# Head stacks of two of four batches made on chip instead of through DRAM

**Profiler page.** The page is one execution under the profiler, slowest core; times in us unless marked ns, Lnnn a source line. Parts: engine busy times, 40 slices in busy tenths (PEclk is TensorE's granted clock), DMA queues, the critical chain, the costliest instruction groups (busy, mean ns, idle before and its releaser), DMA issues. The chain is left out here.

```text
span 794.1 us, 12779 instructions
## 1 busy us (share of the span) xinstructions
PE 670.3 (84%) x4418; PEld 531.6 (67%) x4454; DVE 445.7 (56%) x971; ACT 279.7 (35%) x639; POOL 190.8 (24%) x226
## 2 busy tenths in 40 slices
PE   6579897675688999998998998488988699999993
PEld 5346554454366889887887887255555588888882
DVE  1243576667766554654653564333562367777777
ACT  3023644743415351550460442012344422222220
POOL 4011001211102340540450432111210123343421
PEclk9579998798799999999999999655998989999997
DMA  6996700000000100110110001863530001111101
GB/s 195 209 302 165 180 16 1 8 27 1 0 1 1 28 17 28 38 35 1 37 39 0 1 2 47 211 142 80 121 81 3 0 10 51 40 59 40 40 20 53
DMA packets 36892, 46.23 MB, mean 58 GB/s; under 512 B 4336, under 2 KB 28784, under 8 KB 36848
## 3 DMA queue, kind: packets, MB, share of 16 engines
q1 hardware_dynamic: 36336, 45.52, 21.5%
q10 hardware_dynamic: 512, 0.13, 0.1%
HBM read 31.81 MB, written 13.63 MB: 57 GB/s over the span
## 5 line engine op out<-in xcount | busy, mean ns | idle before, releaser
L1547 DVE TENSOR_REDUCE nmx<-pS 128x4 f32<-128x1024 f32 (+1 forms) x48 | 58.7, 1224 | 110.0 <-PE pS L520 109.9
L1278 ACT ACTIVATE pbuf<-pTO 128x1024 f32<-128x1024 f32 x48 | 49.1, 1023 | 110.5 <-PE pTO L540 110.4
L1121 POOL TENSOR_TENSOR pbuf<-pbuf,rinv 128x512 f32<-128x512 f32 x48 | 49.9, 1040 | 150.2 <-DVE rinv L1590 150.2
L1268 ACT ACTIVATE pbuf<-pS,nmax 128x128 f32<-128x128 f32 (+1 forms) x128 | 52.3, 417 | 92.5 <-DVE nmax L1584 92.4
L1127 POOL TENSOR_TENSOR rstd<-veps,mhalf 128x2 f32<-128x2 f32 x24 | 16.7, 697 | 209.7 <-DVE veps L1612 209.7
L1385 ACT ACTIVATE sg<-pS 128x512 f32<-128x512 f32 x34 | 20.3, 597 | 103.6 <-PE pTO L733 52.2
L920 PEld LDWEIGHTS pG<-wr,hid 128*128 128x128 f32 x408 | 53.3, 191 | 5.0 <-issue 2.5
L1960 DVE SCALAR_TENSOR_TENSOR X<-pG,cwe,X 128x256 f32<-128x256 f32 x136 | 56.2, 476 | 0.0
L920 PE MATMUL pG<-wr,hid 128*128 128x256 f32 x408 | 54.4, 283 | 2.2 <-DVE X L1960 2.2
L873 PE MATMUL pG<-stk,qr 128*128 128x512 f32 x192 | 51.5, 407 | 5.3 <-DVE prT L1763 3.2
L733 PE MATMUL pS<-XTr,wr 128*128 128x512 f32 x204 | 54.2, 402 | 0.0
(11 more groups left out here) (200 smaller groups left out, 1419.1 us busy)
## 6 DMA issues: line engine op xcount, KB each, us to landing
stk<-qk_stacks SPq DMA_DIRECT2D x64, 192.0 KB, 4.6
wqkv<-in_wexp SPq DMA_DIRECT2D x17, 384.0 KB, 3.0
qk_stacks<-kr SPq DMA_DIRECT2D x8, 512.0 KB, 4.6
qk_stacks<-qr SPq DMA_DIRECT2D x8, 512.0 KB, 4.1
ww<-in_wwide SPq DMA_DIRECT2D x8, 512.0 KB, 3.6
qk_stacks<-kr SPq DMA_DIRECT2D x8, 256.0 KB, 3.3
qk_stacks<-qr SPq DMA_DIRECT2D x8, 256.0 KB, 2.6
X<-in_x SPq DMA_DIRECT2D x4, 256.0 KB, 2.8
```

What stands on the lines that cost most here:

```text
L1121: pool.tensor_tensor(v, v, rinv[:, u % N_P, 0:n].unsqueeze(2).broadcast_to(list(v.shape)), ALU.mult).then_inc(normed.sem, 1)
L1268: e = act.activation(dst[:, h, :], src[:, h, :], ACT.Exp, bias=nmax[:, u % N_P, h:h + 1], accum_out=rsum[:, u % N_P, h:h + 1])
L1278: act.activation(pexp[:, n % N_E, :, :], pTT[:, :, :], ACT.Exp).then_inc(n_exp.sem, 1)
L1547: dve.reduce_max(dst, pSS[:, :, :].rearrange("p e (h k) -> p e h k", h=4 if kind == "first" else 2), AX.X, negate=True).then_inc(n_max.sem, 1)
```

**Timings so far.**

- median of 3 runs: 798.35 us (793.94 to 803.98)
- the profiled execution's own time: 796.11 us
- its span: 794.1 us
- TensorE (PE) busy: 670.3 us, 84%
- VectorE (DVE) busy: 445.7 us, 56%
- ScalarE (ACT) busy: 279.7 us, 35%
- GpSimd (POOL) busy: 190.8 us, 24%
- DMA: 46.23 MB, of them the loads of `stk` 64 x 192 KB

**Computes.**

```python
def _L0_attn_ref(x, Wqkv, bqkv, Wout, bout):          # sublayer 0
    q, k, v = jnp.split(jnp.einsum('bsh,oh->bso', x, Wqkv) + bqkv, 3, axis=-1)
    q, k, v = (a.reshape(B, S, 16, 16).transpose(0, 2, 1, 3) for a in (q, k, v))
    scores = jnp.einsum('bhqd,bhkd->bhqk', q, k) * 16 ** -0.5
    attn = jax.nn.softmax(jnp.where(causal, -jnp.inf, scores), axis=-1)
    out = jnp.einsum('bhqk,bhkd->bhqd', attn, v).transpose(0, 2, 1, 3).reshape(B, S, D)
    return jnp.einsum('bsh,oh->bso', out, Wout) + bout

def _L1_xattn_ref(q, latent_kv, Wq, Wkv_expand, Wout):  # sublayer 4
    qp = q @ Wq.T
    k, v = jnp.split(latent_kv @ Wkv_expand.T, 2, axis=-1)
    ...                                               # the same causal attention of 16 heads
    return out @ Wout.T

x = _layernorm(x + _L0_attn_ref(x, ...))
x = _layernorm(x + _L0_xattn_ref(x, ctx_512, ...))
x = _layernorm(x + _L0_ffn_ref(x, ...))
x = _layernorm(x + _L1_attn_ref(x, ...))              # wide: 16 query heads of 128 in 4 groups
x = _layernorm(x + _L1_xattn_ref(x, ctx_512, ...))
x = _layernorm(x + _L1_ffn_ref(x, ...))               # 16 experts and a shared one
```

**Patch.** For batches 0 and 1 of both narrow sublayers the stacks no longer go through DRAM. TensorE multiplies `kr` and `qr` with 0/1 patterns (`rows`, made once by VectorE), four channel groups times two parts, 512 columns each; ScalarE copies the key stacks out of PSUM and adds 1 in the row of ones (`one_row`), VectorE copies the query stacks. The DMA of the row of ones goes. Batches 2 and 3 keep `store_stacks` and `load_stacks`.

```diff
+        DIRECT = (0, 1)
+        COPIES = {"q": ((0, 2), (1,)), "k": ((0, 1), (2,))}
+        def of_channels(b, w, c):
+            return stk[:, slot(b), w, :, :].rearrange("p (m c) s -> p m c s", m=2)[:, :, c, :]
+        def stores(sub):
+            return BATCHES_AT[sub] // B + 1
...
             def max_scores(sub, b, j):
                 half, kind = S_KINDS[j]
-                if j % 3 == 0:
-                    pe.wait_ge(stacked[slot(b)][half], 64 * (slot_uses(sub, b) + 1))
+                if j % 3 == 0 and b in DIRECT:
+                    for which in ("k", "q"):
+                        for j4 in range(4):
+                            result(pe, "rows", sub, b, which, j4)
+                elif j % 3 == 0:
+                    pe.wait_ge(stacked[slot(b)][half], 64 * stores(sub))
...
+            def replicate(sub, b, which):
+                n = BATCHES_AT[sub] + b
+                pe.wait_ge(qk_low, 2 * n + (1 if which == "k" else 2))
+                if n == 0 and which == "k":
+                    pe.wait_ge(rows_made, 4)
+                src = kr if which == "k" else qr
+                for c in range(4):
+                    bank, g = take("rows", sub, b, which, c)
+                    for part in range(2):
+                        a = pe.matmul(bank[:, :].rearrange("p (m s) -> p m s", m=2),
+                                      rows[32 * c:32 * c + 32, 1 if which == "k" else 0, part, :],
+                                      src[32 * c:32 * c + 32, b % 2, :, part, :], start=part == 0, stop=part == 1)
+                    a.then_inc(gfull[g], 1)
...
                     if o == -9:
                         project(sub, b, "q")
+                    for at, which in ((-7, "k"), (-6, "q")):
+                        if o == at and b in DIRECT:
+                            replicate(sub, b, which)
...
-                        if o == -6:
+                        if o == -6 and b not in DIRECT:
                             store_stacks(sub, b)
-                        if o == -5 and b < 2:
-                            load_stacks(sub, b, 0)
-                            load_stacks(sub, b, 1)
...
+            def key_rows(sub, b):
+                if sub == 4:
+                    if b == 0:
+                        act.wait_ge(w_used, G)
+                    else:
+                        for batch in range(B):
+                            wide_full(act, "last", G - 1, "out", batch)
+                elif b == 0:
+                    act.wait_ge(rows_made, 4)
+                for c in range(4):
+                    bank, n = full(act, "rows", sub, b, "k", c)
+                    act.activation(of_channels(b, 1, c), bank[:, :].rearrange("p (m s) -> p m s", m=2), ACT.Identity,
+                                   bias=one_row[:, 0:1]).then_inc(gread[n], 1)
...
                         queries_or_keys(sub, b, "q")
+                    if o == -7 and b in DIRECT:
+                        key_rows(sub, b)
...
+            dve.wait_ge(consts, 2)
+            dve.tensor_reduce(fold[:, :], ident[:, :].rearrange("p (j c) -> p c j", j=4), AX.X, ALU.add).then_inc(rows_made, 1)
+            dve.tensor_tensor(one_row[:, :], ident[:, KQ:KT], ident[:, 64 + KQ:64 + KT], ALU.add).then_inc(rows_made, 1)
+            dve.memset(rows[:, :, :, :].bitcast(F32), 0.0).then_inc(rows_made, 1)
+            dve.wait_ge(rows_made, 3)
+            for w, which in enumerate(("q", "k")):
+                for part in range(2):
+                    v = rows[:, w, part, :].rearrange("p (e r) -> p e r", e=2)[:, :, 0:KQ].rearrange("p e (d x) -> p e d x", x=3)
+                    for x in COPIES[which][part]:
+                        a = dve.tensor_copy(v[:, :, :, x], fold[:, :].rearrange("p (e d) -> p e d", e=2))
+            a.then_inc(rows_made, 1)
+            def query_rows(sub, b):
+                if sub == 4 and b == 1:
+                    for batch in range(B):
+                        wide_full(dve, "last", G - 1, "out", batch)
+                for c in range(4):
+                    bank, n = full(dve, "rows", sub, b, "q", c)
+                    dve.tensor_copy(of_channels(b, 0, c),
+                                    bank[:, :].rearrange("p (m s) -> p m s", m=2)).then_inc(gread[n], 1)
...
                         copy_xT(b, "xT", sub, b)
+                    if o == -4 and b in DIRECT:
+                        query_rows(sub, b)
```

More of the change, by code:

```diff
@@ L129, in build @@
         mT = sb("mT", [NH, 2, P], F32R)
-        ones = sb("ones", [NH, P], F32R)
+        fold = sb("fold", [P, 32])
+        rows = sb("rows", [P, 2, 2, P], F32R)
+        one_row = sb("one_row", [P, 1])
         ou = sb("ou", [P, 512])
@@ L234, in build @@
         consts = sem("consts")
-        ones_set = [sem(f"stack{r}_ones_set") for r in range(2)]
+        rows_made = sem("row_patterns")
         vn_zeroed = sem("values_zeroed")
@@ L792, in stream @@
                         if sub == 0 and s == 0:
-                            pe.wait_ge(consts, 10)
+                            pe.wait_ge(consts, 9)
                         if sub == 4 and s == 0:
@@ L957, in store_stacks @@
                              qr[:, b % 2, :, :, :].bitcast(F32).rearrange("p m x s -> p m (x s)")).then_inc(q_out[b % 2], 16)
[L959 to L964, removed]
             def load_stacks(sub, b, half):
                 n = BATCHES_AT[sub] + b
[L969 to L979, removed]
+                sp.wait_ge(n_turn.sem, n_turn.done(pair_at(sub, b - 2, 3 * half + 2)))
                 if half == 0:
-                    sp.wait_ge(k_out[b % 2], 32 * slot_uses(sub, b) + 32)
-                    sp.wait_ge(q_out[b % 2], 32 * slot_uses(sub, b) + 32)
+                    sp.wait_ge(k_out[b % 2], 32 * stores(sub))
+                    sp.wait_ge(q_out[b % 2], 32 * stores(sub))
                 prs = slice(4 * half, 4 * half + 4)
@@ L993, in stream @@
                     for b, o in early(s):
-                        if o == -6:
+                        if o == -6 and b not in DIRECT:
                             store_stacks(sub, b)
-                        if o == -5 and b < 2:
-                            load_stacks(sub, b, 0)
-                            load_stacks(sub, b, 1)
                     for b, o in tasks(sub, s):
                         for half in range(2):
-                            if o == 6 * half - 5 and b >= 2:
+                            if o == 6 * half - 5 and b not in DIRECT:
                                 load_stacks(sub, b, half)
@@ L1028, in _ @@
             load(bv[:, :], t["bv"].partition_broadcast(P), "bv")
-            for b in range(2):
-                ones_row(b)
             for b in range(2, B):
@@ L1110, in _ @@
             pool.wait_ge(consts, 7)
-            pool.memset(ones[:, :].bitcast(F32), 1.0).then_inc(consts, 1)
-            pool.wait_ge(consts, 8)
             pool.memset(mhalf[:, :], -0.5).then_inc(consts, 1)
@@ L1311, in queries_or_keys @@
                     act.wait_ge(w_used, G)
-                if slot_uses(sub, b) > 0:
-                    act.wait_ge((q_out if which == "q" else k_out)[b % 2], 32 * slot_uses(sub, b))
+                if b not in DIRECT:
+                    for c in range(4):
+                        full(act, "rows", sub, b - 2, which, c)
+                elif sub == 4:
+                    act.wait_ge((q_out if which == "q" else k_out)[b % 2], 32 * stores(0))
                 if n > 0:
@@ L1428, in background @@
                         for w in range(2):
-                            act.wait_ge(q_out[w], 32 * (B // 2))
-                            act.wait_ge(k_out[w], 32 * (B // 2))
+                            act.wait_ge(q_out[w], 32 * stores(0))
+                            act.wait_ge(k_out[w], 32 * stores(0))
                     high_piece(W_PIECES[s - 53], w_hi)
@@ L1934, in _ @@
                 dve.wait_ge(e_step, 4)
-                dve.wait_ge(consts, 10)
+                dve.wait_ge(consts, 9)
                 for q in range(TOPK):
```

**Outcome.** Change in run time: +0.74%.

| | before | after |
|---|---|---|
| median of 20 runs each | 804.29 us (790.72 to 808.33) | 804.18 us (797.79 to 809.92) |
| ratio | | 1.0074 (95% interval 1.0039 to 1.0108) |
| span of the profiled execution | 794.1 us | 803.6 us |
| TensorE busy | 670.3 us | 695.5 us |
| DMA | 46.23 MB | 33.60 MB |

By the ratio the kernel became a little slower. The ratio is taken over undisturbed executions alone, which leaves out far more runs of the kernel before than of the changed one (in a second comparison 11 of 23 against none of 12), while over all runs the two medians are level.

What follows compares the result with a forecast made beforehand. TensorE's wait for batch 0's stack from DRAM was taken as the bound where the change acts; +9.6 us at the first scores, -5 for the clock and -1 for DMA gave about +4: 802 us, range 789 to 813.

Steps and rivals of the forecast that it cites:

- Both waits for DRAM go: Before the first scores of both narrow sublayers: TensorE's waits of 9.24 and 6.29 us for batch 0's stack vanish, 15.5 us.
- The patterns add 12.6 us to each sublayer: On TensorE ahead of batch 0's first scores: four stretches of 8 matmuls at 0.393 us, 3.14 us each, 12.6 us together.
- The copies keep pace with the matmuls and three banks hide most of it: PSUM copies of 0.69 us, shared by ScalarE and VectorE, match two matmuls of 0.79 us; three banks hide most.
- The first scores start 3.3 and 6.3 us later: First and second narrow sublayer: first scores start near 28.0 and 512.3 us, 3.3 and 6.3 us later, +9.6 us.
- Some 2 to 3 us a sublayer come back: First score pairs and perhaps a projection run at the upper clock after a busy TensorE: 2 to 3 us a sublayer.
- Less DMA gives up to 1 us: Less DMA traffic was claimed to return up to 1 us, entered as -1 in the sum.
- The strongest way to the other side: Clock holds through both sublayers' first steps, saving some 6 us each, and freed DMA ends row-maximum waits: 790 us; faster by over 2%, 0.06.
- the price of the patterns: Net delay of the first scores over both narrow sublayers from patterns replacing the DRAM waits: +9.6 us.
- the return: Time expected back after the patterns: 5 us from the upper clock and 1 us from less DMA.

**Why the prediction was right, and where its steps were wrong.**

The forecast was +4 us, or +0.5%, with no change beyond 2% as the likeliest verdict; measured was a ratio of 1.0074 (1.0039 to 1.0108), 1.0053 (1.0014 to 1.0093) in a second comparison, and medians of 804.29 us before and 804.18 us after. The range held it. That the forecast time of 802 us lies so near is in part luck: it was 798.35 us plus 4, from three runs of the kernel before, whose median over 20 runs was 804.29.

The main cause is the one that was forecast, and the timelines show it: the patterns of batch 1 stand in TensorE's order ahead of batch 0's first scores, and together with those of batch 0 they keep TensorE from the scores for longer than the DRAM trip did (four stretches of 10.7 us in all in the first sublayer and 9.8 us in the second, in place of waits of 9.24 and 6.29 us). With batch 1 put back through DRAM the first scores of the first sublayer started at 22.99 us instead of 28.91, and the ratio was 1.0004 (0.9966 to 1.0043). With nothing taken away, but batch 1's patterns moved behind batch 0's first scores, these started at 22.19 us, and 6.6 us sooner in the second sublayer; at the last row maxima the two sublayers together were 0.1 us later than before the change, where the change had +7.8, and the ratio was again 1.0004 (0.9959 to 1.0050). The ratios' intervals touch that of the change, so the timelines carry the greater part of this proof.

Point by point:

- Both waits for DRAM go, 15.5 us. Right: the waits of 9.24 and 6.29 us before the first scores are gone from the timeline.
- The patterns add 12.6 us to each sublayer, 8 matmuls of 0.393 us in each of four stretches. The total was near (10.7 us and, with 2.63, 2.17, 2.68 and 2.27 us, 9.8 us), but the reckoning was wrong twice, and that the total came near is luck.
  First, 0.393 us is the time of one matmul from start to end. In a row they cost far less: where eight patterns went without a wait, with batch 1's matmuls doubled, they took 1.20 us, so that the 32 of a sublayer are, by this estimate, 4.8 us of matmuls. The Trainium skill, "TensorE: Matmul & The Clock Gate", has the two apart, in the sections "Single matmul latency" and "Back-to-back issue gap": by its formulas, given for bf16, an estimate for 512 columns is 0.379 us alone and 0.216 us from one to the next. The trace agrees on the first (383 ns at least for a pattern) and shows the patterns closer together than the second, (1.20 - 0.39) / 7 = 0.12 us.
  Second, the matmuls don't set the length of the last two stretches; waits for other engines do. In the second sublayer batch 1's patterns took 4.95 us up to the scores, with half of the matmuls 5.07 us, with twice as many 6.52 us. TensorE waits there for a chain: ScalarE copies the projected queries twice (2 x 0.6 us), then GpSimd makes their low part (1.27 us) while ScalarE makes the four key copies (2.43 us), which free the PSUM banks for the query patterns (2.3 us). The low part and the banks came within 1 us of each other, the last key copy at 513.56 us after the low part at 512.59, so neither alone sets the end.
- The copies keep pace with the matmuls and three banks hide most of it. This failed: waits of 0.5 to 1.1 us for a bank that ScalarE still read stand in three of the four stretches of the first sublayer, and a query pattern waited for a copy of ScalarE or VectorE in the last stretch of the second.
- The first scores start 3.3 and 6.3 us later. Measured 4.21 us (1.63 in a second profile) and, counted from the end of the wide sublayer, 2.52 us. In the first sublayer the clock makes the difference between the two profiles.
- Some 2 to 3 us a sublayer come back since TensorE stays at the upper clock into the scores. Wrong: nothing came back. The delay was 4.21 us at the first scores and 4.75 at the last row maximum of the first sublayer, 2.52 and 3.02 in the second. The first pairs of scores keep their pace of 2.66 us from maximum to maximum, and the projection among them took 3.78 us as before: TensorE's clock was at its lower level again when the scores began, or within a microsecond. Where batch 1 went through DRAM, the first interval was 2.15 us in both sublayers, so a return of 0.5 us does occur. Worse, the clock went the other way: in the first sublayer the two projections between the patterns took 6.72 us instead of 3.72. In the second profile of the same kernel they took 1.98 and 1.99 us and the first scores started 2.6 us sooner.
- Less DMA gives up to 1 us. The wait for the landed maxima fell from 3.3 to 1.4 us, and the delay of the row maxima fell by 1.6 us (from 6.31 to 4.68) at the first turned scores; it had grown by as much before, so that the sublayer ended no sooner for it.
- The strongest way to the other side was a clock that holds through the first steps, 790 us. It didn't happen in the changed kernel: even in its second profile, where the clock held through most of the patterns, it was at 0.50 from 26 to 29 us, where the scores start.

So the price of the patterns was too high (9.6 us at the first scores, measured 6.7) and the return was too high as well (6 us, measured none). The two errors have opposite signs and cancelled in part: in the two profiles of the changed kernel the two sublayers lost 7.8 and 3.6 us, where +4 was forecast. Not isolated was how much would be won by making the queries' low part sooner or by giving the patterns more than three banks; neither was tried, and the waits named above suggest that the one without the other would win little.

**What to carry to other kernels.**

Work that replaces a DMA wait must be put into the order of the engine that waited, and then everything behind it waits for that work's own inputs, also work that needs none of them: place the preparation of a later batch behind the first use of an earlier one, into waits that exist. Price a run of matmuls by how many fit into a stretch, and look for the chain over the other engines that feeds them; halving or doubling the matmuls shows quickly whether they set the length. Take a gain from the clock into a sum only if rows show a stretch like the one that follows running at the upper clock; here the first scores had not.

**What the runs showed of the hardware that was not expected.**

One program can lose its clock at different moments from one execution to the next. Two profiles of the changed kernel had TensorE busy for 1.86 and 1.97 of 3 us between 11 and 14 us; then one ran the next 3 us at 0.52 of full speed (1.2 GHz) and the other at 1.00 (2.4 GHz), and their first scores started at 28.91 and 26.33 us. The Trainium skill, "TensorE: Matmul & The Clock Gate", Part 1, says that the same kernel can show different numbers of matmuls at the lower clock from run to run; it says so of a kernel's start, and the two profiles show such a difference 14 us in.

Two pattern matmuls of different channel groups, which read different sets of 32 partitions, can run at the same time. In the kernel that makes the high parts alone, one pattern took 0.49 us by itself and two of neighbouring groups took 0.50 us together:

```profile
13.00 0.49 PE L572 MATMUL pG<-kr,rows 32*128 32x512 f32 x1 [0.53 <-ACT stk L1353]
...
512.95 0.50 PE L572 MATMUL pG<-kr,rows 32*128 32x512 f32 x2
```

Between the two narrow sublayers, where these kernels' instructions are the same as before the change, the delay against the kernel before still changed by 1.22 to 6.33 us, from profile to profile of seven (from 4.75 to 6.41 in the change, from -1.37 to 4.96 with batch 0 alone direct). A difference of some 5 us between two single spans of this kernel therefore says nothing; delays counted within one sublayer, and many runs, do. All seven lie on the side of later, against one profile of the kernel before, whose execution (796.11 us) was faster than the median of its kernel (804.29); whether the change has a part in this delay isn't shown.
